# Layers 0 and 3 of a graph network: gathered rows in four groups of buffers instead of two

### Which function is being tuned?

```python
# layer 0
e = edge_attr @ We + be                      # 103125 x 64
msg = relu(x[src] + e)
aggr = segment_sum(msg, dst, num_segments=N)
h = gelu((x + aggr) @ W1 + b1, approximate=False) @ W2 + b2
x = layernorm(x + h)
...                                          # layers 1 and 2
# layer 3
transformed = einsum('nd,rdo->nro', x, weight)      # 16 relations
msg = transformed[src, rel_type] * norm
x = layernorm(x + relu(segment_sum(msg, dst, num_segments=N)))
```

### What does the change do?

The gathered rows get GB = 4 groups of buffers. The two new ones lie in the accumulator's tensor from column 16000 on, which neither pass uses otherwise. The gathers of group gi now wait for the products of group gi - 4, and there are four arrival semaphores. One-hot matrices, message buffers and edge inputs keep two buffers each. The wait of VectorE for the relu of two groups before, ahead of L576, goes. Layer 3 is changed by the same helpers.

```diff
         def gpsimd_gather(table, idx, gb, arrived, o):
             for gi in range(NG):
-                b = gi % 2
-                if gi >= 2:
-                    g.wait_ge(o["mm"].sem, NC_ * (gi - 1))
+                b = gi % GB
+                if gi >= GB:
+                    g.wait_ge(o["mm"].sem, NC_ * (gi - GB + 1))
...
+        GB = 4
+
         def pass_buffers(F):
-            gb = [arena[:, j * K * F:(j + 1) * K * F].rearrange("p (k f) -> p k f", f=F) for j in range(2)]
+            gb = [x.rearrange("p (k f) -> p k f", f=F) for x in (
+                arena[:, 0:K * F], arena[:, K * F:2 * K * F], ACC[:, 16000:16000 + K * F],
+                ACC[:, 16000 + K * F:16000 + 2 * K * F])]
...
-                    sig(f"added_{name}"), [dsig(f"gathered{j}_{name}") for j in range(2)])
+                    sig(f"added_{name}"), [dsig(f"gathered{j}_{name}") for j in range(GB)])
...
             for gi in range(NG):                       # vector_l0
-                b = gi % 2
+                q = gi % GB
                 vector_onehot(gi, oh0, o_l0)
                 v.wait_ge(eam.sem, gi + 1)
-                v.wait_ge(arrived_l0[b].sem, 16 * K * (gi // 2 + 1))
-                if gi >= 2:
-                    v.wait_ge(o_l0["msg"].sem, gi - 1)
-                v.tensor_tensor(out=gb0[b][:, 0:8, :], in0=gb0[b][:, 0:8, :],
+                v.wait_ge(arrived_l0[q].sem, 16 * K * (gi // GB + 1))
+                v.tensor_tensor(out=gb0[q][:, 0:8, :], in0=gb0[q][:, 0:8, :],
...
             for gi in range(NG):                       # scalar_l0
-                b = gi % 2
+                b, q = gi % 2, gi % GB
...
-                a.activation(mb[b][:, :, 0:64], gb0[b], ACT.Relu).then_inc(*o_l0["msg"].one())
+                a.activation(mb[b][:, :, 0:64], gb0[q], ACT.Relu).then_inc(*o_l0["msg"].one())
...
             for gi in range(NG):                       # vector_step_pass, tensor_step_pass (layer 3)
-                b = gi % 2
+                b = gi % GB
...
-                    v.wait_ge(arrived[b].sem, 16 * K * (gi // 2 + 1))
+                    v.wait_ge(arrived[b].sem, 16 * K * (gi // GB + 1))
```

More of the change, by code:

```diff
@@ L569, in vector_l0 @@
             for gi in range(NG):
-                b = gi % 2
+                q = gi % GB
                 vector_onehot(gi, oh0, o_l0)
                 v.wait_ge(eam.sem, gi + 1)
-                v.wait_ge(arrived_l0[b].sem, 16 * K * (gi // 2 + 1))
-                if gi >= 2:
-                    v.wait_ge(o_l0["msg"].sem, gi - 1)
-                v.tensor_tensor(out=gb0[b][:, 0:8, :], in0=gb0[b][:, 0:8, :],
+                v.wait_ge(arrived_l0[q].sem, 16 * K * (gi // GB + 1))
+                v.tensor_tensor(out=gb0[q][:, 0:8, :], in0=gb0[q][:, 0:8, :],
                                 in1=ps[6][:, :].rearrange("p (k f) -> p k f", f=64), op=ALU.add).then_inc(*V.one())
-                v.tensor_tensor(out=gb0[b][:, 8:K, :], in0=gb0[b][:, 8:K, :],
+                v.tensor_tensor(out=gb0[q][:, 8:K, :], in0=gb0[q][:, 8:K, :],
                                 in1=ps[7][:, 0:64 * (K - 8)].rearrange("p (k f) -> p k f", f=64),
@@ L1572, in tensor_step_pass @@
                 else:
-                    t.wait_ge(arrived[b].sem, 16 * K * (gi // 2 + 1))
+                    t.wait_ge(arrived[b].sem, 16 * K * (gi // GB + 1))
                 tensor_products(gi, gb[b], oh, D, o, added)
```

### Where does the old version spend its time?

One profiled execution on the slowest core, in us unless ns is written; L12 is line 12 of the kernel. 1 busy time (PEld: TensorE's weight loads), 2 busy tenths in 40 slices (PEclk: granted clock), 3 DMA queues, 4 the chain that ended last, 5 costly groups with the idle time before them and its releaser, 6 DMA issues. The chain is left out here.

```text
span 11314.5 us, 119568 instructions
## 1 busy us (share of the span) xinstructions
PE 6548.6 (58%) x43869; PEld 5766.9 (51%) x43869; DVE 4109.7 (36%) x8386; ACT 1993.0 (18%) x4948; POOL 6282.3 (56%) x5804
## 2 busy tenths in 40 slices
PE   4555634554466645545355565565699999972222
PEld 3545524443455544444335555555497779842222
DVE  5555523335344452333443333333512221223333
ACT  0000012221133320222212333333001110010000
POOL 4666677776677765777756676675400000017776
PEclk7555567766677775767657777777598889866656
DMA  4444352221233321222124444443096669621111
GB/s 160 157 143 155 108 46 55 55 55 24 78 98 98 99 54 32 55 55 55 37 77 108 109 110 108 109 113 83 5 372 249 248 250 358 267 111 23 23 23 23
DMA packets 451598, 1241.86 MB, mean 110 GB/s; under 512 B 157362, under 2 KB 233139, under 8 KB 411041
## 3 DMA queue, kind: packets, MB, share of 16 engines
q1 hardware_dynamic: 213988, 744.49, 18.6%
q0 software_dynamic: 237024, 489.72, 18.1%
HBM read 1096.42 MB, written 137.35 MB: 109 GB/s over the span
## 5 line engine op out<-in xcount | busy, mean ns | idle before, releaser
L1119 PE MATMUL ps<-pool 128*106 128x128 f32 (+2 forms) x19344 | 2964.4, 320 | 1240.1 <-issue 508.9
L1119 PEld LDWEIGHTS ps<-pool 128*106 128x106 f32 (+2 forms) x19344 | 2785.5, 197 | 1383.8 <-issue 634.5
L441 POOL DMA_INDIRECT pool<-t,ACC x806 | 862.5, 1070 | 2220.9 <-issue 2166.2
L460 PE MATMUL ps<-pool 128*65 128x128 f32 (+1 forms) x3224 | 691.7, 402 | 1383.3 <-DVE pool L1558 651.3
L1077 ACT ACTIVATE ACC<-ps 72x256 f32 (+1 forms) x2418 | 1010.2, 418 | 2480.6 <-remote 1591.1
L715 POOL DMA_INDIRECT cnt_d<-pool x806 | 1030.0, 1278 | 591.0 <-PE ps L1296 221.9
L460 PEld LDWEIGHTS ps<-pool 128*65 128x65 f32 (+1 forms) x3224 | 616.0, 216 | 1449.4 <-issue 1290.8
L1144 POOL DMA_INDIRECT pool<-d_h,srcT_s x806 | 880.7, 1093 | 531.0 <-issue 206.6
L441 POOL DMA_INDIRECT pool<-i_x,srcT_s x806 | 839.4, 1041 | 485.3 <-issue 230.7
L1144 POOL DMA_INDIRECT pool<-b_h,srcT_s x806 | 855.4, 1061 | 326.7 <-issue 219.9
L1144 POOL DMA_INDIRECT pool<-a_h,srcT_s x806 | 835.5, 1037 | 328.4 <-issue 236.1
(11 more groups left out here) (248 smaller groups left out, 6874.0 us busy)
## 6 DMA issues: line engine op xcount, KB each, us to landing
ACC<-cnt_d SPq DMA_DIRECT2D x206, 1600.0 KB, 8.8
pool<-cnt_d SPq DMA_DIRECT2D x104, 1600.0 KB, 8.7
cnt_d<-pool SPq DMA_DIRECT2D x31, 3200.0 KB
pool<-key_d SPq DMA_DIRECT2D x62, 832.0 KB
pool<-seg_d SPq DMA_DIRECT2D x204, 64.5 KB
pool<-i_x,srcT_s POOLq DMA_INDIRECT x806
cnt_d<-pool POOLq DMA_INDIRECT x806
pool<-a_h,srcT_s POOLq DMA_INDIRECT x806
```

The source lines that it names most:

```text
L441: g.indirect_dma_start(out=gb[b][:, k, :], out_offset=None, in_=table, in_offset=bass.IndirectOffsetOnAxis(ap=idx[:, c:c + 1], axis=0)).th ...
L460: mm = t.matmul(ps[u % 6][0:FA, 128 * i:128 * i + 128], msg[:, k0 + i, :], oh[b][:, k0 + i, :], start=True, stop=True)
L1119: mm = t.matmul(o, gbr[:, tile % RT, M * i:M * i + M], oh, start=True, stop=True)
```

### How fast was the old version?

| what | before |
|---|---|
| median of 3 runs (lowest, highest) | 11304.03 us (11298.05, 11310.22) |
| the profiled execution: its own time, span | 11315.81 us, 11314.5 us |
| GpSimd busy over the span | 6282.3 us, 56% |
| TensorE busy over the span | 6548.6 us, 58% |
| VectorE busy over the span | 4109.7 us, 36% |
| layer 0, first to last gather | 74.9 to 1326.4 us |
| layer 3, first to last gather | 10122.5 to 11276.8 us |

### What was predicted before the run?

The prediction took GpSimd's gathers to bound layer 0's edge pass and set the pace in layer 3. From 11304 us it took 102 us for layer 0 and 0 for layer 3, giving 11202 us, range 11180 to 11245 us.

### What happened to the run time?

About level: a run takes 0.42% more time than it did.

| what | before | after |
|---|---|---|
| median (lowest, highest; number of runs) | 11302.67 us (11255.53, 11335.42; 20) | 11348.23 us (11311.61, 11380.08; 20) |
| ratio to before, 95% interval | | 1.0042, 1.003 to 1.0054 |
| the profiled execution: its own time, span | 11315.81 us, 11314.5 us | 11377.86 us, 11376.5 us |
| layer 0, VectorE's add of the edge term: first to last group | 1232.7 us | 1268.1 us |
| layer 3, VectorE's weighing: first to last group | 1139.0 us | 1149.6 us |

The change makes the kernel 0.42% slower, about 46 us. The last two rows of the table take the start of the first and of the last such instruction from the trace. They hold 46 us between them (35 us in layer 0, 11 us in layer 3); the profiled execution as a whole was 62 us longer, and the rest lies in the layers between, which the change does not touch.

The account below looks back on a forecast made before the run.

Parts of the forecast that it names:

- GpSimd's 112.0 us of waiting for buffers in layer 0: Layer 0 gathers: GpSimd waits 112.0 us, in 13 pieces, for products of the group two back; to be taken off.
- less 10 us: End of layer 0's pass: about 10 us kept for a last group that may land late, leaving 102 us.
- a change that adds no work can only remove time: Both edge passes: gathers running further ahead only remove time in which GpSimd stands still for a buffer.
- a group's gathered data landed late: Layer 0, before L576: late data idles VectorE 21.55 us, so products are late and GpSimd idles 13.79 us.
- 16.03 us for a group "left alone": Layer 0 consumers: left alone, they take one group per 16.03 us, read between two starts of L576.
- 994 us: Layer 0 consumers: 62 groups take about 994 us, so they can make up a late group.
- GpSimd, at 1139.5 us, the limit: Layer 0 gathers: GpSimd without its waits needs 1139.5 us and sets the end of the stage.
- Layer 3 was forecast unchanged: Layer 3 gathers: no wait for the products, the pace is GpSimd's own, so the gain is 0.
- rings shared with the fills: Layer 0: gathers fill the large fills' DMA rings, transfers land later; about 20 us extra, 11325 us; slower chance 0.03.

### Why was the prediction wrong?

- The prediction, 11202 us, took GpSimd's 112.0 us of waiting for buffers in layer 0 as time on the path, which more buffers would give back, less 10 us. That step failed, and with it the premise that a change that adds no work can only remove time. Measured were 11348.23 us, 46 us slower than before. The waits were the effect of late consumers. When the gathers could run four groups ahead, GpSimd's waits for the products grew from 112.0 to 136.9 us in layer 0, and the layer took 35 us longer, 1268.1 us instead of 1232.7 from its first to its last group.
- The cause of the lateness was read wrongly. The prediction said that a group's gathered data landed late (a wait of VectorE of 21.55 us, put down to "remote"). The gathers of that group had ended at 716.7 us and TensorE's edge products at 717.0 us; at 736.14 us SyncE's next load, which waits for TensorE's signal, was issued within 0.01 us of VectorE's going on. So the wait was for TensorE's signal. More buffers for rows could not shorten it.
- The main cause of the slowdown is the run-ahead itself: beside the indirect gathers TensorE at times slows down or falls silent, and the longest silences ended only when GpSimd had come to the end of its free buffers, up to 7.4 us after its last gather. Where GpSimd has not yet used up its lead, as in the first groups, four groups of buffers let it go on for longer before it stops, and the silence lasted longer. At the second group of layer 0 TensorE's signal came 36.3 us after its last recorded product, where before the group was on time; over layer 0 the late signals grew from 124.5 to 195.2 us. Shown is this much: with the four groups of buffers kept and only the gathers' pace put back to two groups ahead, the kernel took 11421.95 us against 11423.99 us for the kernel before on the same chip, so it is the run-ahead and not the place of the buffers. With no gathers after the fourth group, no later signal was late and a group took 16.1 us or less. With the start of layer 0 held to two groups ahead, the long silence moved to the sixth group, 54 us, and ended 7.4 us after the gathers stopped. That the stop of the gathers ends a silence is argued from such timing. Most silences (10 of 14 with four groups, 9 of 11 with two) were shorter and ended while the gathers went on.
- What the change was meant to do it did: VectorE's waits put down to gathered rows in layer 0 went from 84.9 us to none. From the third group on the pass was 9 us shorter than before, too little to pay for the 44.6 us by which the third group came later.
- The claim that the consumers need 16.03 us for a group "left alone" was right, 16.1 us, in the run without later gathers. The prediction took it for their pace beside the gathers, and so gave them 994 us and made GpSimd, at 1139.5 us, the limit. It had no term for TensorE's late signals, 124.5 us in the kernel before, and so none for their growth to 195.2 us.
- Layer 3 was forecast unchanged, since GpSimd never waits there for products. With four ahead in layer 3 alone the kernel was 13 us slower (1.0017, interval 1.0005 to 1.0029): TensorE made its passes 0.7 to 2.1 us apart in eight stretches, with 145 us of pauses in sum, of which little reached the total. The three traces with four ahead in this layer, one of them with the fills of layer 0 put behind that layer (1149.6, 1152.3, 1146.3 us from first to last group), stand above the four with two ahead (1139.0, 1141.8, 1143.3, 1135.8 us), by 9.4 us in the mean.
- The way to the other side that the prediction named, rings shared with the fills, gave 11325 us, with a chance of 0.03 for a clearly slower kernel. Its sign was right, and so was that the consumers are later and the waits only move; its mechanism was not the main one. With the fills moved behind the pass, layer 0 took 1234.0 us instead of the 1261.9 us of the same chip with them in place, but the second group's signal was still 37.7 us late. Nor do the two share a queue: in 1000 us of layer 3, where GpSimd's gathers are the only transfers issued, all data packets are in the profile's queue q0, none in q1, which carries SyncE's loads and fills.

### What carries over to other kernels?

An engine that waits for a free buffer is not shown to be the limit; ask first what its consumer waits for, and see who else goes on at the same instant, for that names the signal. Where gathers from GpSimd run beside TensorE, letting them run further ahead can slow TensorE; measure the run-ahead by itself, with the buffers in place and only the wait changed. A wait that looks like loss may also cut short a bad stretch of another engine; here the longest stretches ended at such a wait.

### What did the hardware show that was not expected?

- TensorE, in fp32 products beside indirect gathers, has stretches in which single instructions (weight load and matmul in turn) start 0.7, 1.4 or 2.1 us apart, where they take about 0.2 us a pass otherwise; steps of 0.70 us recur. The granted clock is 0.50 in them (from 10645 to 10678 us, say), and at 0.50 TensorE also made 28 passes in 6 us. They came in every pass of layer 3 with four groups ahead (eight, nine and eight stretches, with 182, 208 and 145 us of pauses), in none of the four with two ahead, and not in the one with no gathers behind the fourth group.
- The silences of layer 0 look alike: all 26 passes are recorded, and the signal comes up to 54 us later. Where a silence outlasts GpSimd's last buffer, the signal came up to 7.4 us after the gathers stopped. Whether it is the same effect as in layer 3 was not shown.
- What TensorE lacks in these stretches stays open. The supply of instructions is a candidate. The Trainium skill, "Runtime: NRT & Kernel Launch", section "Instruction fetch mechanics", says that an engine refills its instructions over a DMA queue of its own in blocks of 256. This case's trace speaks against a block that comes late: the DMA view of the kernel after, from 106 to 179 us, which spans the slow passes and the silence, has no packet of either instruction queue, only these, and TensorE went on without one (one packet of each came just before, between 104 and 106 us):

```profile
q1 hardware_dynamic: 1922, 5.36, 21.4%
q0 software_dynamic: 1346, 1.38, 9.4%
```

- Whether it is GpSimd's own work on a gather or the DMA traffic behind it that slows TensorE was not tried. Heavy traffic is not needed: in the silence of the second group, from 143 to 156 us, the DMA engines were busy 0.11 of the time, at 20 GB/s.
- The same kernel before took 11302.67 us on the first chip and 11423.99 us on another, 1.1% apart, more than the effect studied, so total times are compared on one chip only. The times of single layers come from traces on different chips; the two kernels paced by two groups throughout, on the first chip and on the slower one, differ by 0.7 us in layer 0 and 2.8 us in layer 3.
